# Starting the expert blocks one step earlier, with two expert units swapped and the weight splits moved

## The chip, the cores and the metric

The kernel runs on 1 core of one Trainium2 chip. The metric is device microseconds of one execution. The core has a matrix engine (PE, with its weight loads shown apart as PEld), a vector engine (DVE), a scalar engine for activations (ACT), GpSimd (POOL) and a queue engine that issues transfers (SP). Each engine works through its own instructions in the order in which they are written; engines wait for one another by semaphores.

## What is computed

The input `x` is 32 sequences of 32 time steps with 128 features, and `cond` gives 128 numbers per sequence. Four layers are added onto `x`, one after the other:

```
x = x + rnn0(x, cond)        # h_t = tanh(x_t Wx0 + b0 + h_{t-1} Wh0), 32 steps
x = x + rnn1(x, cond)        # the same with its own weights, on the new x
x = x + moe(x, cond)         # gate over 4 experts, best two kept, plus one shared expert
x = x + out(x, cond)         # x times a 128x128 weight, scaled per sequence
# one expert e:  gelu(x @ up[e] + b1[e]) @ down[e] + b2[e],  up 128x512, down 512x128
# expert 1 is masked out for t in 10..19, expert 2 for t in 0..9
```

The gate of the third layer needs means over all 32 time steps of the second recurrence's result, so it is known only after both recurrences; the products of an expert need only the time steps that they read.

## The kernel before, in words

Features stand on the 128 partitions, and a column is one (time step, sequence) pair, 32 columns to a time step. One table-like loop `for s in range(ALL_STEPS)` is written out on PE, ACT and DVE alike, so a **step** `s` is a place in the order of each engine, not a time.

In steps 0 to 37 the two recurrences run. Step `s` holds the matmul of the first recurrence for t = s (line 724) and, six steps later (`LAG`), that of the second for t = s - 6 (line 736). ACT answers each with a tanh (lines 320 and 324), which the next step's matmul of that recurrence waits for. Every fourth step (s divisible by 4 for the first, s - 6 divisible by 4 for the second recurrence) a matmul of the inputs for four time steps is added (lines 701 and 713); some of the first ones are placed by `WX0_STEP` and `WX1_STEP`. All these stand on even steps from step 10 on. Up to step 14 PE also does matmuls whose result nobody reads (`keep_warm`, line 665), one each in steps 8, 10, 12 and 14.

The expert work is cut into 12 **units** (`UNITS`): an expert and a stretch of time steps. A unit has four **blocks**, one for each 128 of the 512 hidden features. Block k does an `up(k)` on PE, a gelu on ACT (line 334), and three blocks later (`AHEAD`) a `down(k)`. `slot(s)` says what a step holds: from `FILL0` on, every second step begins with an up, the steps between them hold the down. Units 0 and 1 are plain: one f32 matmul for an up (line 757) and a down (line 782). The others are done in two halves of precision: three matmuls for an up (lines 759 to 761), three for a down (lines 786 to 788), on a high and a low part of weights, inputs and hidden values. DVE makes these parts: `split_up` and `split_down` (lines 393 to 402, four passes over 128x512 for an expert, placed by `SPLIT_STEP`), `x2_round` and `x2_rest` (lines 467 and 472, for one half of the 32 time steps, placed by `X2_SPLIT`) and `hidden_split` (lines 483 and 487; from block 15 on ACT makes the high part, line 339).

The order inside a step matters below. On PE: the recurrent matmuls, an input matmul, the unread matmul, then the up or the down (except that an input matmul without an entry in the two tables comes first in its step). On ACT: the tanh of the step, then the gelu of the step's up, so that the gelu of step s stands ahead of the tanh of step s + 1.

```
def slot(s):
    k, half = (s - FILL0) // 2, (s - FILL0) % 2
    return (k if s >= FILL0 and half == 0 and k < BLOCKS else None,
            k - AHEAD if half == 1 and 0 <= k - AHEAD < BLOCKS else None)
```

An up of a unit that is not plain waits for the split of its expert's weights and for the split of the half of x2 that it reads (`x2_ready`, line 472). A routed unit whose last down stands ahead of the gate's weights (`end_step(u) < GATE_END`) is early: ACT copies its result to `y_sb` (line 345) and POOL weights and adds it later. The others are late: DVE weights them (line 519) and POOL adds them.

Of the kernel before, what the change touches and what calls it, by code (L numbers as in the profile page):

```python
# [5 lines left out]
B, T, D, H, E = 32, 32, 128, 512, 4  # L6
N = B * T
P = 128
NB = H // P
HEAD, WRIST = T // 3, 2 * (T // 3)  # L10
# [3 lines left out]
SHARED = E  # L14


LAG = 6
STEPS = T + LAG
G = 4
FILL0 = LAG + 5  # L20
AHEAD = 3

UNITS = [
    (SHARED, 0, 4), (0, 0, 8), (SHARED, 4, 16), (3, 0, 16), (SHARED, 16, T), (1, 0, HEAD),
    (0, 8, 24), (3, 16, T), (2, HEAD, 26), (1, WRIST, T), (0, 24, T), (2, 26, T),
]
LAST = len(UNITS) - 1
# [2 lines left out]

ALL_STEPS = FILL0 + 2 * (BLOCKS + AHEAD)
GATE_STEP = STEPS + 1
# [8 lines left out]
WEIGHT_ORDER = [SHARED, 0, 3, 1, 2]  # L43

X_CHUNKS = [(0, 1, 0, None), (1, 2, 1, 1), (2, 4, 2, 3), (4, 8, 0, 4)]
SPLIT_ORDER = [SHARED, 3, 1, 0, 2]
SPLIT_STEP = {SHARED: (11, 13), 3: (17, 20), 1: (25, 27), 0: (29, 31), 2: (32, 34)}
WX0_STEP = {1: 2, 2: 6, 3: 10, 4: 14}
WX1_STEP = {0: 5, 1: 9, 2: 12}


X2_SPLIT = [LAG + 16, LAG + 32]


WARM_START, WARM_WAIT = 7, 2
# [12 lines left out]
def build(nc, x, cond, wx0, wh0, b0, wx1, wh1, b1, gate_w, gate_b, time_w, time_b,  # L68
# [4 lines left out]
    with ctx:  # L73
        def sb(name, shape, dt=f32):
            return ctx.enter_context(nc.sbuf_tensor(name, shape, dt))
# [26 lines left out]
        hid = sb("hid", [P, HB, H])  # L102
        hid_hi = sb("hid_hi", [P, HB, H], f32r)
        hid_lo = sb("hid_lo", [P, HB, H], f32r)
        y_sb = sb("y_sb", [P, 2, H])
        mix = sb("mix", [P, N])
        wy = sb("wy", [P, 2, H])
        LAST_TILE = GROUPS[-1][0]
# [78 lines left out]
        def end_step(u):  # L187
            return FILL0 + 2 * (u * NB + NB - 1 + AHEAD) + 1

        early_units = [u for u in routed_units if end_step(u) < GATE_END]  # L190
        late_units = [u for u in routed_units if end_step(u) >= GATE_END]
        weight_rank = {e: i for i, e in enumerate(SPLIT_ORDER)}

# [9 lines left out]
# [4 lines that stand above are left out]
# [104 lines left out]
        def _(act):  # L311
# [37 lines left out]
            for s in range(ALL_STEPS):  # L349
                if s < STEPS:  # L350
                    recurrent(s)
                if s == 0:
                    nc.scalar.activation(sig[:, 0, :], condT, ACT.Tanh, scale=0.5).then_inc(sig_tanh, 1)
                if s == FILL0:
                    act.wait_ge(bias_col_ready, 1)
# [12 lines left out]
        def _(dve):  # L368
# [22 lines left out]
            def split_up(e):  # L391
                dve.wait_ge(up_in[e], 16)
                nc.vector.tensor_copy(up_hi[:, e, :], up_raw[:, e, :]).then_inc(up_top, 1)
                dve.wait_ge(up_top, weight_rank[e] + 1)
                nc.vector.tensor_tensor(up_lo[:, e, :], up_raw[:, e, :], up_hi[:, e, :].bitcast(f32),
                                        ALU.subtract).then_inc(up_ready, 1)

            def split_down(e):
                dve.wait_ge(dn_in[e], 16)
                nc.vector.tensor_copy(dn_hi[:, e, :, :], dn_raw[:, e, :, :]).then_inc(dn_top, 1)  # L400
                dve.wait_ge(dn_top, weight_rank[e] + 1)
                nc.vector.tensor_tensor(dn_lo[:, e, :, :], dn_raw[:, e, :, :], dn_hi[:, e, :, :].bitcast(f32),
                                        ALU.subtract).then_inc(dn_ready, 1)
# [60 lines left out]
            def x2_round(h):  # L464
                cols = slice(h * N // 2, (h + 1) * N // 2)
                dve.wait_ge(x2_sum, (h + 1) * T // (2 * G))
                nc.vector.tensor_copy(x2_hi[:, cols], x2T[:, cols]).then_inc(x2_top, 1)

            def x2_rest(h):
                cols = slice(h * N // 2, (h + 1) * N // 2)  # L470
                dve.wait_ge(x2_top, h + 1)
                nc.vector.tensor_tensor(x2_lo[:, cols], x2T[:, cols], x2_hi[:, cols].bitcast(f32),
                                        ALU.subtract).then_inc(x2_ready, 1)
# [129 lines left out]
            for s in range(ALL_STEPS):  # L603
# [24 lines left out]
                for h in range(2):  # L628
                    if s == X2_SPLIT[h]:
                        x2_round(h)  # L630
                    if s == X2_SPLIT[h] + 1:
                        x2_rest(h)
                for e in SPLIT_ORDER:
                    if SPLIT_STEP[e][0] == s:
                        split_up(e)
                    if SPLIT_STEP[e][1] == s:
                        split_down(e)
# [24 lines left out]
        def _(pe):  # L662
# [162 lines left out]
            for s in range(ALL_STEPS):  # L825
# [23 lines left out]
                if s == DEMOD_STEP:  # L849
                    pe.wait_ge(demod_in, 2)  # L850
                    nc.tensor.matmul(y_ps[1][:, 0:D], ys_sq[:].rearrange("p t b -> p (t b)"), w3_sq[:],
                                     start=True, stop=True).then_inc(demod_ps, 1)
                if s == FILL0:
                    pe.wait_ge(bias_col_ready, 1)
# [42 lines left out]
```

## Time and profile before

| | us |
|---|---|
| median of 3 runs (93.28 to 104.7) | 93.46 |
| the profiled execution | 93.77 |
| its span, first to last instruction | 91.9 |
| PE busy in it | 84.8 (92%) |
| DVE busy | 62.1 (68%) |
| ACT busy | 59.0 (64%) |
| POOL busy | 17.0 (19%) |

The mean granted PE clock is 0.995 of full speed. The profiled execution is 1.9 us longer than its span; what lies around the span is not part of the trace. A duration of a matmul in the trace includes its way through the array, so matmuls that follow one another overlap in the trace, and what one costs PE is the time from its start to the start of the next. For ACT and DVE likewise the distance between two starts is a little shorter than the duration. "Idle before" in square brackets at the end of a row is the time in which the engine did nothing ahead of that instruction, and what ended it.

### The profile page before, as it was taken

How to read it: one execution, taken by the hardware profiler on the slowest of the kernel's cores; microseconds unless marked ns; L12 is line 12 of the kernel's file. 1: busy time of each engine (PE TensorE's matmuls, PEld its weight loads, DVE VectorE, ACT ScalarE, POOL GpSimd, SP SyncE). 2: the span in 40 equal slices, each digit the busy share in tenths (PEclk: the TensorE clock that was granted, in tenths of full speed). 3: DMA queues.
4: the chain of work that ended last, by engine and by line, in shares of the span. 5: the costliest groups of instructions: out<-in, count | busy, mean ns of one | idle time of the engine just before them, and what ended most of it. 6: DMA issues, size and time to landing. Idle time of an engine off the chain costs nothing.

```text
span 91.9 us, 1557 instructions
## 1 busy us (share of the span) xinstructions
PE 84.8 (92%) x494; PEld 70.5 (77%) x494; DVE 62.1 (68%) x164; ACT 59.0 (64%) x146; POOL 17.0 (19%) x30
## 2 busy tenths in 40 slices
PE   5999999999999999999799999999999999999800
PEld 1366889789999996878488898888888889999600
DVE  0022624999967999999985889674663848659820
ACT  0513466677776776555579989798988999923000
POOL 5870000000000000000000000199250233770000
PEclk9999999999999999999999999999999999999997
DMA  0585899300000000000000000000000000000221
GB/s 10 161 207 145 273 302 345 96 0 0 0 7 0 0 7 0 0 0 0 0 0 0 0 0 7 0 0 0 0 0 0 4 0 0 0 11 13 78 85 52
DMA packets 6246, 4.14 MB, mean 45 GB/s; under 512 B 515, under 2 KB 5566, under 8 KB 6238
## 3 DMA queue, kind: packets, MB, share of 16 engines
q1 hardware_dynamic: 5862, 3.82, 14.2%
q0 software_dynamic: 192, 0.14, 0.6%
q10 hardware_dynamic: 184, 0.08, 0.3%
q8 instruction: 4, 0.07, 0.3%
q14 instruction: 4, 0.03, 0.1%
HBM read 3.52 MB, written 0.52 MB: 44 GB/s over the span
## 4 chain that ended last, share of the span: by engine, by line
PE 89%; ACT 3%; DVE 1%; issue 1%; DVEq 0%
PE hid_ps L759 9%; PE y_ps L786 8%; PE hid_ps L761 8%; PE hid_ps L760 8%; PE y_ps L788 8%; PE y_ps L787 8%; PE y_ps L665 7%; PE rnn_ps L736 6%; PE rnn_ps L724 5%; PE hid_ps L757 5%; PE y_ps L782 4%; PE hid_ps L724 2%; PE rnn_ps L713 2%; ACT hid L334 2%; PE rnn_ps L701 2%; PE rnn_ps L799 1%
## 5 line engine op out<-in xcount | busy, mean ns | idle before, releaser
L487 DVE TENSOR_TENSOR hid_lo<-hid_ps,hid_hi 128x512 fp32r<-128x512 f32 (+3 forms) x29 | 17.5, 606 | 10.0 <-ACT hid_hi L339 9.5
L334 ACT ACTIVATE hid_ps<-hid_ps,bias_col 128x512 f32<-128x512 f32 (+3 forms) x29 | 17.3, 595 | 4.1 <-PE hid_ps L761 2.8
L339 ACT ACTIVATE hid_hi<-hid_ps 128x512 fp32r<-128x512 f32 (+3 forms) x29 | 15.4, 532 | 0.9
L759 PE MATMUL hid_ps<-x_hi,up_hi 128*128 128x512 f32 (+3 forms) x36 | 13.6, 378 | 0.7 <-issue 0.7
L786 PE MATMUL y_ps<-hid_hi,dn_hi 128*128 128x512 f32 (+3 forms) x36 | 13.6, 377 | 0.0
L334 ACT ACTIVATE hid<-hid_ps,bias_col 128x128 f32<-128x128 f32 (+4 forms) x19 | 9.4, 496 | 5.9 <-PE hid_ps L757 2.9
L761 PE MATMUL hid_ps<-x_hi,up_lo 128*128 128x512 f32 (+3 forms) x36 | 13.0, 360 | 0.0
L760 PE MATMUL hid_ps<-x_lo,up_hi 128*128 128x512 f32 (+3 forms) x36 | 13.0, 360 | 0.0
L787 PE MATMUL y_ps<-hid_hi,dn_lo 128*128 128x512 f32 (+3 forms) x36 | 12.9, 358 | 0.0
L788 PE MATMUL y_ps<-hid_lo,dn_hi 128*128 128x512 f32 (+3 forms) x36 | 12.9, 358 | 0.0
L320 ACT ACTIVATE h<-rnn_ps,cond_col 128x32 f32<-128x32 f32 x24 | 6.8, 285 | 7.7 <-PE rnn_ps L724 7.7
L736 PE MATMUL rnn_ps<-h,wh_sb 128*128 128x32 f32 x56 | 10.4, 268 | 0.4 <-ACT h L324 0.4
L285 POOL TENSOR_TENSOR w_ys<-w_bc,ysT 128x32 f32<-128x32 f32 x1 | 0.3, 257 | 53.1 <-DVE w_bc L656 53.1
L736 PEld LDWEIGHTS rnn_ps<-h,wh_sb 128*128 128x128 f32 x56 | 8.5, 190 | 1.5 <-ACT h L324 1.2
L724 PEld LDWEIGHTS rnn_ps<-h,wh_sb 128*128 128x128 f32 x48 | 7.6, 189 | 2.1 <-ACT h L320 1.3
L665 PE MATMUL y_ps<-warm_src 128*128 128x512 bf16 x20 | 8.1, 491 | 1.1 <-DVE warm_src L369 1.1
L324 ACT ACTIVATE h<-rnn_ps,cond_col 128x32 f32<-128x32 f32 x28 | 8.0, 286 | 1.3 <-PE rnn_ps L736 1.2
L724 PE MATMUL rnn_ps<-h,wh_sb 128*128 128x32 f32 x48 | 8.6, 261 | 0.2 <-ACT h L320 0.2
L759 PEld LDWEIGHTS hid_ps<-x_hi,up_hi 128*128 128x128 f32 x36 | 6.8, 188 | 2.0 <-issue 1.1
L280 POOL TENSOR_TENSOR mix<-mix,wy 128x512 f32<-128x512 f32 (+2 forms) x5 | 5.8, 1151 | 10.5 <-DVE wy L519 7.3
L761 PEld LDWEIGHTS hid_ps<-x_hi,up_lo 128*128 128x128 f32 x36 | 6.8, 188 | 0.9
L788 PEld LDWEIGHTS y_ps<-hid_lo,dn_hi 128*128 128x128 f32 x36 | 6.8, 188 | 0.9
(142 smaller groups left out, 145.8 us busy)
## 6 DMA issues: line engine op xcount, KB each, us to landing
up_raw<-in_L_cond_ew SPq DMA_DIRECT2D x4, 256.0 KB, 5.9
dn_raw<-in_L_cond_ew SPq DMA_DIRECT2D x4, 256.0 KB, 5.8
out<-o_sb SPq DMA_DIRECT2D x7, 64.0 KB
x_tok<-in_x SPq DMA_DIRECT2D x4, 96.0 KB, 2.9
up_raw<-in_L_cond_sw SPq DMA_DIRECT2D x1, 256.0 KB, 2.7
dn_raw<-in_L_cond_sw SPq DMA_DIRECT2D x1, 256.0 KB, 3.1
x_tok<-in_x SPq DMA_DIRECT2D x2, 64.0 KB
wh_sb<-in_L_cond_Wh SPq DMA_DIRECT2D x2, 64.0 KB, 2.9
```

What stands on the lines that cost most here:

```text
L334: nc.scalar.activation(gelu_out(k, n), hid_ps[k % HPS][:, 0:n], ACT.Gelu_apprx_tanh, bias=bias_col[:, e * NB + j:e * NB + j + 1]).then_inc ...
L339: nc.scalar.activation(hid_hi[:, k % HB, 0:n], gelu_out(k, n), ACT.Identity).then_inc(hid_top_act, 1)
L487: nc.vector.tensor_tensor(hid_lo[:, k % HB, 0:n], gelu_out(k, n), hid_hi[:, k % HB, 0:n].bitcast(f32), ALU.subtract).then_inc(hid_ready, 1)
L665: nc.tensor.matmul(into[:].rearrange("p (r c) -> p r c", c=P), warm_src[:], warm_src[:].rearrange("p (r c) -> p r c", r=1).broadcast_to([P ...
L724: nc.tensor.matmul(rnn_view(0, t)[:, t % G, :], wh0_sb[:], h1[:, t, :], start=False, stop=True, skip_group_check=True).then_inc(pre1_ready, 1)
L736: nc.tensor.matmul(rnn_view(1, t)[:, t % G, :], wh1_sb[:], h2[:, t, :], start=False, stop=True, skip_group_check=True).then_inc(pre2_ready, 1)
L759: nc.tensor.matmul(o, up_hi[:, e, w], x2_hi[:, c0:c0 + n], start=True, stop=False)
L760: nc.tensor.matmul(o, up_hi[:, e, w], x2_lo[:, c0:c0 + n], start=False, stop=False)
L761: nc.tensor.matmul(o, up_lo[:, e, w], x2_hi[:, c0:c0 + n], start=False, stop=True).then_inc(hid_mm, 1)
L786: nc.tensor.matmul(o, dn_hi[:, e, j, :], h_hi, start=j == 0, stop=False)
L787: nc.tensor.matmul(o, dn_lo[:, e, j, :], h_hi, start=False, stop=False)
L788: last = nc.tensor.matmul(o, dn_hi[:, e, j, :], h_lo, start=False, stop=j == NB - 1)
```

## The change

`FILL0` goes from 11 to 10, so every up and every down moves one step earlier: ups now stand on even steps and downs on odd ones, the other way round from before, and the loop has one step less in all. The unit of expert 1 (t below 10) and the shared unit (t 16 to 32) change places. Expert 1's unit so becomes an early one, for which `y_sb` gets a third buffer. The weight splits are placed at other steps, in another order, and the split of the second half of x2 four steps later.

```
-FILL0 = LAG + 5
+FILL0 = LAG + 4
...
-    (SHARED, 0, 4), (0, 0, 8), (SHARED, 4, 16), (3, 0, 16), (SHARED, 16, T), (1, 0, HEAD),
+    (SHARED, 0, 4), (0, 0, 8), (SHARED, 4, 16), (3, 0, 16), (1, 0, HEAD), (SHARED, 16, T),
...
-SPLIT_ORDER = [SHARED, 3, 1, 0, 2]
-SPLIT_STEP = {SHARED: (11, 13), 3: (17, 20), 1: (25, 27), 0: (29, 31), 2: (32, 34)}
+SPLIT_ORDER = [SHARED, 3, 0, 1, 2]
+SPLIT_STEP = {SHARED: (8, 10), 3: (12, 17), 0: (20, 24), 1: (26, 28), 2: (31, 34)}
...
-X2_SPLIT = [LAG + 16, LAG + 32]
+X2_SPLIT = [LAG + 16, LAG + 36]
...
-        y_sb = sb("y_sb", [P, 2, H])
+        y_sb = sb("y_sb", [P, 3, H])
```

PE, steps 10 to 12, before. L724 and L736 are the recurrent matmuls, L701 and L713 the input matmuls, L665 the unread one, L757 an up:

```order
L724 MATMUL rnn_ps<-h,wh_sb 128x32
L736 MATMUL hid_ps<-h,wh_sb 128x32
L701 MATMUL hid_ps<-xT,wx_sb 128x128
L665 MATMUL y_ps<-warm_src 128x512
L724 MATMUL rnn_ps<-h,wh_sb 128x32
L736 MATMUL hid_ps<-h,wh_sb 128x32
L757 MATMUL hid_ps<-x2T,up_raw 128x128
L724 MATMUL hid_ps<-h,wh_sb 128x32
L736 MATMUL hid_ps<-h,wh_sb 128x32
L713 MATMUL rnn_ps<-x1T,wx_sb 128x128
L665 MATMUL y_ps<-warm_src 128x512
```

The same three steps now:

```order
L724 MATMUL rnn_ps<-h,wh_sb 128x32
L736 MATMUL hid_ps<-h,wh_sb 128x32
L701 MATMUL hid_ps<-xT,wx_sb 128x128
L665 MATMUL y_ps<-warm_src 128x512
L757 MATMUL hid_ps<-x2T,up_raw 128x128
L724 MATMUL rnn_ps<-h,wh_sb 128x32
L736 MATMUL hid_ps<-h,wh_sb 128x32
L724 MATMUL hid_ps<-h,wh_sb 128x32
L736 MATMUL hid_ps<-h,wh_sb 128x32
L713 MATMUL rnn_ps<-x1T,wx_sb 128x128
L665 MATMUL y_ps<-warm_src 128x512
L757 MATMUL hid_ps<-x2T,up_raw 128x128
```

The first up went from the end of step 11 to the end of step 10, behind the input matmul and the unread one; step 11 keeps only the two recurrent matmuls. ACT's first gelu (L334) moves with it, here steps 10 to 12 of ACT now:

```order
L320 ACTIVATE h<-rnn_ps,cond_col 128x32
L324 ACTIVATE h<-hid_ps,cond_col 128x32
L334 ACTIVATE hid<-hid_ps,bias_col 128x128
L320 ACTIVATE h<-rnn_ps,cond_col 128x32
L324 ACTIVATE h<-hid_ps,cond_col 128x32
L320 ACTIVATE h<-hid_ps,cond_col 128x32
L324 ACTIVATE h<-hid_ps,cond_col 128x32
L334 ACTIVATE hid<-hid_ps,bias_col 128x128
```

Before, the gelu stood one step later, behind the two tanh of step 11. On DVE, around steps 38 to 44, the split of the second half of x2 (L467 and L472) moves behind other work; a piece of the difference, where L535 to L538 are the gate's sums, L494 a shared unit's result and L487 a hidden split:

```order
-L467 CAST x_hi<-x2T 128x512
 L535 TENSOR_TENSOR agg<-sums 128x32
 L536 TENSOR_TENSOR agg<-sums 128x32
 L538 TENSOR_TENSOR agg<-agg,sums 128x32
+L494 SCALAR_TENSOR_TENSOR mix<-y_ps,bias_col,x2T 128x384
+L487 TENSOR_TENSOR hid_lo<-hid_ps,hid_hi 128x512
+L467 CAST x_hi<-x2T 128x512
+L487 TENSOR_TENSOR hid_lo<-hid_ps,hid_hi 128x320
 L472 TENSOR_TENSOR x_lo<-x2T,x_hi 128x512
```

The unit that reads this half has moved four blocks later too.

## Rows read from the trace of the kernel before

**Rows 1.** Busy us by stretch, with counts: PE, PEld, DVE, ACT, POOL; clock, DMA.

```profile
48.00:52.00 4.00, 4.00 (x20) 3.33 (x19) 2.64 (x11) 3.89 (x9) 0.00 (x0) 1.00 0.00 0
```

**Rows 2.** Timeline of PE, steps 10 to 16: start us, us, line, tile, form, count.

```profile
13.72 0.41 PE L724 MATMUL rnn_ps<-h,wh_sb 128*128 128x32 f32 x2
...
14.19 0.47 PE L701 MATMUL hid_ps<-xT,wx_sb 128*128 128x128 f32 x2
14.49 0.38 PE L665 MATMUL y_ps<-warm_src 128*128 128x512 bf16 x1
14.71 0.30 PE L724 MATMUL rnn_ps<-h,wh_sb 128*128 128x32 f32 x2
...
16.38 0.30 PE L724 MATMUL hid_ps<-h,wh_sb 128*128 128x32 f32 x2
...
16.74 0.47 PE L757 MATMUL hid_ps<-x2T,up_raw 128*128 128x128 f32 x2
17.06 0.41 PE L724 MATMUL hid_ps<-h,wh_sb 128*128 128x32 f32 x2
...
19.08 0.41 PE L724 MATMUL rnn_ps<-h,wh_sb 128*128 128x32 f32 x2
```

**Rows 3.** Timeline of PE, steps 21, 22, 27 and 35 to 39.

```profile
24.02 0.68 PE L757 MATMUL hid_ps<-x2T,up_raw 128*128 128x256 f32 x2
24.54 0.30 PE L724 MATMUL rnn_ps<-h,wh_sb 128*128 128x32 f32 x2
...
25.12 0.47 PE L782 MATMUL y_ps<-hid,dn_raw 128*128 128x128 f32 x2
...
29.78 0.42 PE L759 MATMUL hid_ps<-x_hi,up_hi 128*128 128x384 f32 x1
...
30.40 0.38 PE L701 MATMUL rnn_ps<-xT,wx_sb 128*128 128x128 f32 x2
...
37.69 0.48 PE L759 MATMUL hid_ps<-x_hi,up_hi 128*128 128x512 f32 x1
...
38.48 0.30 PE L736 MATMUL rnn_ps<-h,wh_sb 128*128 128x32 f32 x2
...
39.60 0.41 PE L736 MATMUL rnn_ps<-h,wh_sb 128*128 128x32 f32 x2 [0.20 <-ACT h L324]
...
40.62 0.34 PE L786 MATMUL y_ps<-hid_hi,dn_hi 128*128 128x384 f32 x1
...
41.15 0.40 PE L759 MATMUL hid_ps<-x_hi,up_hi 128*128 128x512 f32 x1
```

**Rows 4.** Timeline of ACT: a gelu of each width, and what starts behind it.

```profile
17.25 0.37 ACT L334 ACTIVATE hid<-hid_ps,bias_col 128x128 f32<-128x128 f32 x1
17.51 0.28 ACT L320 ACTIVATE h<-hid_ps,cond_col 128x32 f32<-128x32 f32 x1
...
24.74 0.47 ACT L334 ACTIVATE hid<-hid_ps,bias_col 128x256 f32<-128x256 f32 x1 [0.23 <-PE hid_ps L757]
25.11 0.28 ACT L320 ACTIVATE h<-rnn_ps,cond_col 128x32 f32<-128x32 f32 x1
...
30.60 0.58 ACT L334 ACTIVATE hid<-hid_ps,bias_col 128x384 f32<-128x384 f32 x1 [0.33 <-PE hid_ps L761]
31.08 0.28 ACT L320 ACTIVATE h<-rnn_ps,cond_col 128x32 f32<-128x32 f32 x1
...
38.68 0.69 ACT L334 ACTIVATE hid<-hid_ps,bias_col 128x512 f32<-128x512 f32 x1 [0.50 <-PE hid_ps L761]
39.27 0.28 ACT L324 ACTIVATE h<-rnn_ps,cond_col 128x32 f32<-128x32 f32 x1
```

**Rows 5.** Timeline of PE, the gap ahead of block 16.

```profile
43.52 0.40 PE L788 MATMUL y_ps<-hid_lo,dn_hi 128*128 128x512 f32 x1
44.59 0.48 PE L759 MATMUL hid_ps<-x_hi,up_hi 128*128 128x512 f32 x1 [0.67 <-issue]
```

**Rows 6.** Timeline of DVE, the last pass of the split of x2.

```profile
43.80 0.68 DVE L472 TENSOR_TENSOR x_lo<-x2T,x_hi 128x512 fp32r<-128x512 f32 x1
```

## The prediction, made before the result was known

> **What bounds the kernel now.** I read the busy time by stretch first. Once both recurrences are over PE is busy without a break and runs at the full granted clock [rows 1], so from there on only fewer or earlier matmuls would shorten the run. Two places are different. In steps 10 to 37 the order is dictated by two recurrences, and PE has work to fill in between; there I read PE's timeline step by step [rows 2, 3] beside ACT's [rows 4]. And ahead of block 16 PE stands still once [rows 5]. So the sum has two terms: what the move of every block by one step does to steps 10 to 37, and what the swap and the later split do to that gap.
>
> **How long a step can be.** A step has two lower limits. The first is PE's own work, read as distances between starts. Two recurrent matmuls take 0.47 us when they come out of a wait or behind something short (13.72 to 14.19) and 0.36 us otherwise (16.38 to 16.74); an input matmul takes 0.30 (14.19 to 14.49), the unread matmul 0.22 (to 14.71), an up of 128 columns 0.32 (16.74 to 17.06) [rows 2]. An up of 256 columns takes 0.52 (24.02 to 24.54), the two recurrent matmuls with an input matmul between them 0.58 (24.54 to 25.12), an up of 384 columns 0.62 (29.78 to 30.40), one of 512 columns 0.79 (37.69 to 38.48), a down of 384 columns 0.53 (40.62 to 41.15) [rows 3].
>
> The second limit is the way through ACT: the next recurrent matmul waits for a tanh, and if an up has just been done, its gelu stands ahead of that tanh. From the start of the up to the start of the gelu it is 0.51, 0.72, 0.82 and 0.99 us for 128, 256, 384 and 512 columns, and the tanh starts 0.26, 0.37, 0.48 and 0.59 us after the gelu [rows 2 to 4]. The recurrent matmul starts 0.33 us after its tanh: 39.27 to 39.60, with PE idle for 0.20 [rows 3, 4]. Counted from the recurrent matmul that stands right behind the up (so less the up's own length), the way is 0.51 + 0.26 + 0.33 - 0.32 = 0.78 us for 128 columns, and in the same way 0.90, 1.01 and 1.12 us for the others. **The step behind an up cannot be shorter than that.**
>
> Before, the step behind an up is an even one, and the even steps carry the input matmuls, the unread ones and the downs. Step 12, for one, has 0.47 + 0.30 + 0.22 us of PE work, more than 0.78, and nothing waits: two pairs of steps take 13.72 to 17.06, that is 1.67 each [rows 2]. Now the ups stand on the even steps as well, and the steps behind them are left with two recurrent matmuls and a small down, or none.
>
> **First term, steps 10 to 37, pair by pair.** Pairs 10/11 and 12/13: 0.47 + 0.30 + 0.22 + 0.32 = 1.31 for the even step, and 0.78 for the odd one, where PE has work for 0.36: 2.09 against 1.67, +0.42 each. Pair 14/15 took 2.02 (17.06 to 19.08) because the gate's small matmul stands in it; the same reasoning gives 2.34, counting that matmul at 0.25 since 0.10 of the old pair was a matmul out of a wait: +0.32. Together +1.16.
>
> From 19.08, where step 16 starts, to the up of block 14 at 41.15 it took 22.07 us [rows 2, 3]. Both kernels have done the same blocks by that point. Now: 16/17 takes 0.47 + 0.32 + 0.78 = 1.57. Pairs 18/19 and 22/23 take (0.58 + 0.10) + 0.52 + 0.90, and then 0.30 for an input matmul, which itself waits for the last tanh, so 2.40 each. Pairs 20/21 and 24/25 take 0.36 + 0.52 + 0.90 = 1.78 each. Pair 26/27: 0.68 + 0.62 + 1.01 + 0.30 = 2.61. Pair 28/29: 0.36 + 0.62 + 1.01 = 1.99. Pair 30/31: 0.68 + 0.62 + 1.21 = 2.51, since the first matmul of step 32 belongs to the second recurrence, whose tanh comes about 0.2 after the other. From step 32 only the second recurrence runs, at half a pair's matmul time: 32/33 takes 0.24 + 0.62 + 1.01 + 0.30 = 2.17, 34/35 takes 0.18 + 0.79 + 1.12 = 2.09, and 36/37, whose odd step ends with no tanh that PE would wait for, 0.24 + 0.79 + 0.18 + 0.53 = 1.74. The sum is 23.04 against 22.07, +0.97, although the down of block 10 (0.53) now lies within step 37 and no longer behind it. **First term: 1.16 + 0.97 = +2.1 us.**
>
> Its bounds: twelve odd steps carry the wait. If each return through ACT is 0.1 us quicker than the rows I took, the term is +0.9. If each odd step also pays 0.04 more, it is +2.6. I take 2.1, as the waits of rows 3 are of this very kind.
>
> On these distances the Trainium skill has a price of its own: "ScalarE: Activation LUTs", "What ACT_TABLE_LOAD costs", gives an activation with a bias operand about 0.28 us plus 0.83 ns per column, less 0.09 when they follow one another, by which the four gelus are estimated at 0.29, 0.40, 0.51 and 0.61 us from start to start. By that page each odd step would be about 0.03 longer, some 0.4 us in all; the rows here are shorter, and the sum goes by them.
>
> **Second term, the gap.** Block 16 belonged to the shared unit for t 16 to 32 and waited for the second half of x2, whose last pass on DVE runs from 43.80 to 44.48 [rows 6]; PE's last matmul before starts at 43.52, the next at 44.59 [rows 5]. 1.07 less the 0.26 of one matmul (a third of 0.79 [rows 3]) is 0.81, and some 0.1 for a start out of a wait. Now blocks 16 to 19 are expert 1's, which read only the first half, and the shared unit comes with block 20, eight steps later, the x2 split four steps later. DVE also loses one expert's split from this stretch. **Second term: -0.9 us**, between 0 (DVE late for another reason) and -1.0.
>
> **What costs nothing.** The shared expert's split in steps 8 and 10 now stands on DVE ahead of the first x2 sum, which the up of block 0 waits for. DVE's passes over 512 columns are of at most 0.68 us [rows 6], and that up comes after an input and an unread matmul, so I count 0 to 0.2, inside the bound above. These weights are the first that SP asks for; no DMA is added or reordered. The other splits come far ahead of their users. Expert 1's unit takes one pass off DVE, and adds one copy to ACT and one multiplication to POOL; nobody waits for POOL's until the last groups of output. The last step that falls away removes no instruction: PE has the same matmuls as before.
>
> **Sum.** 93.77 + 2.1 - 0.9 = 95.0 us for the profiled execution. That one lies 0.31 above the median, so against 93.46 the forecast is **94.7 us**, +1.3%. With the bounds, 93.4 to 96.1. A difference under 2%, that is from 91.6 to 95.3 us, is about what a measurement of this kernel can't tell from no change.
>
> **Rivals.**
>
> *The steps are the limit and a step is saved.* If the tanh came back fast enough that odd steps cost only PE's work, the first term would be the down of block 10 moved into idle time, -0.53, and with -0.9 the result 92.0. For it: before, PE's steps of rows 2 show no idle time, so the limit could be lower than I read. Against it: the 0.20 us wait at 39.60, behind a gelu, is just the limit reached [rows 3, 4]. Chance 0.12.
>
> *ACT becomes the bound behind step 42* (slower than before by over 2%). ACT is busy for 3.89 of 4.00 us while it does two passes for each block of 512 columns [rows 1]. Blocks 20 to 23 are now such blocks and meet the 320-column downs of expert 1. PE needs for such a pair about 0.69 + 0.43 = 1.13 us (an estimate, by columns from the 0.79 less 0.1 for the start), where a pair of 512 took it 1.39; ACT at 3.89 of 4.00 needs some 1.2 to 1.35, and the added copy to `y_sb`, about a gelu's 0.5. That is 0.1 to 0.2 for each of four blocks and 0.5: 0.9 to 1.3 in all. It decides once the lead of three blocks, about 1 us of spare time, is used up; then the result is 95.4 to 96.0. Chance 0.14.
>
> *The gap only moves.* DVE is late for block 20 or a hidden split, and 0.9 us are lost somewhere between blocks 16 and 23: 95.6. DVE's 2.64 of 4.00 us in rows 1 speak against it, its split passes one behind the other for it. Chance 0.10.
>
> *PE's clock falls.* The odd steps leave PE idle for about 0.4 in 2.1 us, where it had no idle time. In the rows the clock is 1.00 [rows 1]. If steps 10 to 15 ran at 1.2 instead of 2.4 GHz, the work of a pair would be 3.34 instead of a length of 2.09: +3.7 in three pairs, 98.4. The Trainium skill, "TensorE: Matmul & The Clock Gate", Part 1, says that the clock is gated to half when the engine has been idle. By that rule, were the idle time enough, this would follow. Chance 0.04.
>
> **How the numbers follow.** The forecast has 0.60, the rivals 0.12, 0.14, 0.10 and 0.04. Slower by over 2%: all of ACT's (0.14) and the clock's (0.04), half of the moved gap's (0.05), since 95.6 lies close to the bound, and 0.05 of the forecast's own upper end, 0.28 together. Faster by over 2%: a third of the first rival, 0.04. Within 2%: 0.68. The range 92.6 to 96.0 leaves out most of the first rival (0.09), the clock's (0.04) and the ends of the two slow ones (0.07). The forecast alone has 93.4 to 95.6.
>
> **What would show it.** In the changed profile, step 11 and step 13 of PE should each show 0.4 us of idle time that a tanh (line 320) ends, and ACT a gelu of line 334 right ahead of that tanh; the up of block 14 should start near 43.3 instead of 41.15; there should be no idle time ahead of block 16, and from there to the end the same distances as before. If pairs 10/11 and 12/13 come out at 1.7 instead of 2.1 us the first term is wrong; if PE waits again between blocks 16 and 24, the second is.

## The result, and the profile after

The changed kernel is **slower**: 1.0267 times the kernel before, 95% interval 1.0173 to 1.0361. Two of its four executions ran at a lower granted clock, which is why the plain median is 101.25 us; such executions are left out of every ratio, median and comparison here and below. The other two took 96.12 and 96.01 us, against 93.28, 93.46 and 93.97 before on the same chip. That it is slower is clear of the noise; whether by more than 2% is not, as the interval begins at 1.0173. The forecast was 94.7 us with a range to 96.0, so the time lies just outside it, on the slow side. The profiled execution took 96.12 us. The top of its page (span, busy time by engine, PE's busy tenths):

```profile
span 94.2 us, 1558 instructions
PE 86.5 (92%) x494; PEld 70.6 (75%) x494; DVE 62.1 (66%) x163; ACT 58.8 (62%) x147; POOL 17.9 (19%) x31
PE   5999998889999999999999999999999999999900
```

The seventh to ninth figures of PE's line, 14.1 to 21.2 us, have fallen from 9 to 8: that is where the first pairs stand that the forecast made longer. The rest of this text cuts the span at two instructions that both kernels have, the first matmul of step 10 and the up of block 14:

| us | step 10 starts | step 10 to up of block 14 | from there to the end of the span | both together |
|---|---|---|---|---|
| before | 13.72 | 27.43 | 50.75 | 78.18 |
| changed | 14.07 | 29.95 | 50.18 | 80.13 |
| forecast, changed | 13.72 | 29.56 | 49.85 | 79.41 |

So the +2.30 us of span are +0.35 ahead of step 10, +2.52 in the pairs, and -0.57 behind them. The end of the span is known to 0.1 us only, so figures of the last two columns hold to about 0.05.

**The pairs.** PE's timeline, steps 10 to 14 of the changed kernel (start us, us, line, tile, form, count, idle time and what ended it), to be held against [rows 2]:

```profile
14.85 0.38 PE L665 MATMUL y_ps<-warm_src 128*128 128x512 bf16 x1
15.19 0.46 PE L757 MATMUL hid_ps<-x2T,up_raw 128*128 128x128 f32 x2
15.48 0.31 PE L724 MATMUL rnn_ps<-h,wh_sb 128*128 128x32 f32 x2
...
16.34 0.41 PE L724 MATMUL hid_ps<-h,wh_sb 128*128 128x32 f32 x2 [0.33 <-ACT h L320]
...
17.33 0.38 PE L757 MATMUL hid_ps<-x2T,up_raw 128*128 128x128 f32 x2
17.55 0.31 PE L724 MATMUL hid_ps<-h,wh_sb 128*128 128x32 f32 x2
...
18.34 0.41 PE L724 MATMUL hid_ps<-h,wh_sb 128*128 128x32 f32 x2 [0.27 <-ACT h L320]
```

ACT's timeline at the first of these waits:

```profile
15.74 0.37 ACT L334 ACTIVATE hid<-hid_ps,bias_col 128x128 f32<-128x128 f32 x1 [0.71 <-PE hid_ps L757]
16.01 0.28 ACT L320 ACTIVATE h<-rnn_ps,cond_col 128x32 f32<-128x32 f32 x1
```

Steps 12 and 14 begin with a wait that a tanh ends, and ahead of that tanh stands the gelu of the up. Step 13 lasts 17.55 to 18.34, 0.79 us. PE's timeline around step 19, which ends with the input matmul of step 20:

```profile
23.49 0.30 PE L724 MATMUL rnn_ps<-h,wh_sb 128*128 128x32 f32 x2
...
24.48 0.46 PE L701 MATMUL rnn_ps<-xT,wx_sb 128*128 128x128 f32 x2 [0.17 <-ACT h L320]
24.78 0.31 PE L724 MATMUL rnn_ps<-h,wh_sb 128*128 128x32 f32 x2
```

**Behind the pairs.** The gap of [rows 5] is gone: block 16 starts 0.24 us after the matmul ahead of it, the length of that matmul. But a wait stands at 58.69 that was not there before. PE's timeline at both places:

```profile
46.38 0.40 PE L788 MATMUL y_ps<-hid_lo,dn_hi 128*128 128x512 f32 x1
46.62 0.31 PE L759 MATMUL hid_ps<-x_hi,up_hi 128*128 128x320 f32 x1
...
58.06 0.40 PE L761 MATMUL hid_ps<-x_hi,up_lo 128*128 128x512 f32 x1
58.69 0.50 PE L786 MATMUL y_ps<-hid_hi,dn_hi 128*128 128x512 f32 x1 [0.23 <-DVE hid_lo L487]
```

From 58.06 to 58.69 is 0.63 us where such a matmul costs 0.23, so 0.40 are lost. It is the down of block 22, behind the up of block 25: PE waits between blocks 16 and 24 again, which the prediction had named as the sign that its second term is wrong. ACT's timeline ahead of it, with the gate's tanh (L362) and the two copies to `y_sb` (L345):

```profile
50.58 0.44 ACT L339 ACTIVATE hid_hi<-hid_ps 128x320 fp32r<-128x320 f32 x1
51.58 0.21 ACT L362 ACTIVATE gt<-gt 32x4 f32<-32x4 f32 x1 [0.57 <-DVE gt L547]
51.69 0.67 ACT L345 ACTIVATE y_sb<-y_ps,bias_col 128x512 f32<-128x512 f32 x1
52.26 0.46 ACT L334 ACTIVATE hid_ps<-hid_ps,bias_col 128x320 f32<-128x320 f32 x1
...
56.65 0.52 ACT L345 ACTIVATE y_sb<-y_ps,bias_col 128x320 f32<-128x320 f32 x1
```

DVE's timeline at the hidden split that PE then waits for, with the gate's weights (L575 to L583) ahead of it:

```profile
56.05 0.69 DVE L487 TENSOR_TENSOR hid_lo<-hid_ps,hid_hi 128x512 fp32r<-128x512 f32 x1
56.66 0.13 DVE L575 TENSOR_REDUCE gt<-gt 32x1 f32<-32x4 f32 x1
...
57.75 0.28 DVE L583 TENSOR_TENSOR w_diag<-ident,gt 32x128 f32<-32x128 f32 x1
57.97 1.27 DVE L487 TENSOR_TENSOR hid_lo<-hid_ps,hid_hi 128x512 fp32r<-128x512 f32 x2
```

ACT stands still for 0.57 us because the gate's logits are late on DVE, with a copy and a gelu queued behind the gate's tanh. From 51.58 on it has no pause, and the second copy, the one that the swap added, takes 0.40 of it (56.65 to the next start at 57.05). The hidden split then meets 1.3 us of small gate instructions on DVE (56.66 to 57.97), and PE runs out of finished blocks.

### The profile page after: what moved, and what is told of

Same layout as the page of the kernel before. It is cut to its first block, busy times and chain, and to the rows that moved or that the text cites. A ratio compares the mean times of both kernels' runs of the same rounds, so it can differ in the third digit from the quotient of the medians.

```text
span 94.2 us, 1558 instructions
## 1 busy us (share of the span) xinstructions
PE 86.5 (92%) x494; PEld 70.6 (75%) x494; DVE 62.1 (66%) x163; ACT 58.8 (62%) x147; POOL 17.9 (19%) x31
## 3 DMA queue, kind: packets, MB, share of 16 engines
q1 hardware_dynamic: 5862, 3.82, 14.1%
## 4 chain that ended last, share of the span: by engine, by line
PE 70%; DVE 11%; ACT 9%; issue 5%; DVEq 0%; ACTq 0%
PE y_ps L665 7%; PE y_ps L786 5%; PE hid_ps L759 5%; PE hid_ps L757 5%; PE hid_ps L761 5%; PE hid_ps L760 5%; PE y_ps L788 5%; PE y_ps L787 5%; PE rnn_ps L736 5%; PE rnn_ps L724 5%; ACT hid L334 5%; DVE hid_lo L487 4%; PE y_ps L782 3%; PE rnn_ps L701 3%; PE rnn_ps L713 2%
## 5 line engine op out<-in xcount | busy, mean ns | idle before, releaser
L487 DVE TENSOR_TENSOR hid_lo<-hid_ps,hid_hi 128x512 fp32r<-128x512 f32 (+3 forms) x29 | 17.5, 606 | 9.8 <-ACT hid_hi L339 9.2
L334 ACT ACTIVATE hid_ps<-hid_ps,bias_col 128x512 f32<-128x512 f32 (+3 forms) x29 | 17.2, 594 | 3.1 <-PE hid_ps L761 1.8
L334 ACT ACTIVATE hid<-hid_ps,bias_col 128x128 f32<-128x128 f32 (+4 forms) x19 | 9.4, 496 | 7.8 <-PE hid_ps L757 4.9
L736 PE MATMUL rnn_ps<-h,wh_sb 128*128 128x32 f32 x56 | 10.3, 266 | 0.3 <-ACT h L324 0.2
L724 PEld LDWEIGHTS rnn_ps<-h,wh_sb 128*128 128x128 f32 x48 | 8.0, 195 | 2.7 <-ACT h L320 2.3
L736 PEld LDWEIGHTS rnn_ps<-h,wh_sb 128*128 128x128 f32 x56 | 8.6, 191 | 1.3 <-ACT h L324 1.1
L665 PE MATMUL y_ps<-warm_src 128*128 128x512 bf16 x20 | 8.4, 510 | 1.1 <-DVE warm_src L369 1.1
L724 PE MATMUL rnn_ps<-h,wh_sb 128*128 128x32 f32 x48 | 8.6, 262 | 0.3 <-ACT h L320 0.3
L786 PEld LDWEIGHTS y_ps<-hid_hi,dn_hi 128*128 128x128 f32 x36 | 6.8, 189 | 1.7 <-DVE hid_lo L487 0.9
L760 PEld LDWEIGHTS hid_ps<-x_lo,up_hi 128*128 128x128 f32 x36 | 6.8, 188 | 0.8
```

What stands on the lines that cost most here:

```text
L334: nc.scalar.activation(gelu_out(k, n), hid_ps[k % HPS][:, 0:n], ACT.Gelu_apprx_tanh, bias=bias_col[:, e * NB + j:e * NB + j + 1]).then_inc ...
L487: nc.vector.tensor_tensor(hid_lo[:, k % HB, 0:n], gelu_out(k, n), hid_hi[:, k % HB, 0:n].bitcast(f32), ALU.subtract).then_inc(hid_ready, 1)
L665: nc.tensor.matmul(into[:].rearrange("p (r c) -> p r c", c=P), warm_src[:], warm_src[:].rearrange("p (r c) -> p r c", r=1).broadcast_to([P ...
L724: nc.tensor.matmul(rnn_view(0, t)[:, t % G, :], wh0_sb[:], h1[:, t, :], start=False, stop=True, skip_group_check=True).then_inc(pre1_ready, 1)
L736: nc.tensor.matmul(rnn_view(1, t)[:, t % G, :], wh1_sb[:], h2[:, t, :], start=False, stop=True, skip_group_check=True).then_inc(pre2_ready, 1)
L760: nc.tensor.matmul(o, up_hi[:, e, w], x2_lo[:, c0:c0 + n], start=False, stop=False)
```

## The experiments

In all of them the table's cuts are read from the run's own profile; the ratio is to the kernel before, timed beside it on the same chip. Kernels that are alike up to the up of block 14 agree there to 0.01 us (29.95 and 29.96, 26.40 and 26.41).

| us | step 10 starts | to up of block 14 | to the end | both | ratio, 95% interval |
|---|---|---|---|---|---|
| before plus step earlier | 14.04 | 29.77 | 52.59 | 82.36 | 1.048 [1.041, 1.055] |
| changed, no swap | 14.12 | 29.97 | 52.41 | 82.38 | 1.051 [1.046, 1.056] |
| before plus new split places | 14.11 | 27.63 | 50.26 | 77.89 | 0.997 [0.993, 1.001] |
| changed, step not earlier | 14.34 | 27.66 | 49.70 | 77.36 | 0.996 [0.993, 1.000] |
| the same, gelus behind | 13.46 | 27.05 | 50.39 | 77.44 | 0.998 [0.994, 1.001] |
| changed, gate tanh later | 13.90 | 29.96 | 49.84 | 79.80 | 1.024 [1.016, 1.031] |
| changed, inputs on odd steps | 13.15 | 28.64 | 50.21 | 78.85 | 1.009 [1.006, 1.013] |
| changed, gelus behind | 14.08 | 27.48 | 50.74 | 78.22 | 1.002 [0.999, 1.006] |
| both of these | 13.34 | 26.40 | 50.46 | 76.86 | 0.987 [0.983, 0.991] |
| both, and gate tanh later | 13.21 | 26.41 | 49.98 | 76.39 | 0.980 [0.976, 0.984] |

**The step alone.** The kernel before with one line changed.

```
-FILL0 = LAG + 5
+FILL0 = LAG + 4
```

> The kernel before with FILL0 = 10 and nothing else of the change. Theory (the steps behind an up are too empty): steps 10 to 37 get about 2.4 us longer, as in the changed kernel, the gap ahead of block 16 stays at about 0.8, so 95.5 to 96.3 us against 93.4. Rival (the loss lies in the swap and the splits, behind step 38): no more than 0.5 us from before, 93.0 to 93.9.

97.91 us, more than expected. The pairs cost nearly what they cost in the changed kernel (+2.34 against +2.52), but the gap ahead of block 16, instead of staying, grew from 0.81 to 2.25 us.

**The change without the step.**

```
-FILL0 = LAG + 4
+FILL0 = LAG + 5
```

> The changed kernel with FILL0 = 11 again: swap, third buffer, weight splits and x2 split of the change, but no shift. Theory: the gap ahead of block 16 goes (-0.8) and some of it comes back as a wait for a hidden split around block 22, so -0.3 to -0.9 against before, 92.5 to 93.1 us. Rival (swap and splits cost the time): 95 to 96 us.

93.27 us, hardly to be told from no change; in the profile it is 0.82 less than before from step 10 to the end, and PE waits for nothing behind step 38 up to the last output. So the loss belongs to the step earlier, and the rest of the change wins about 1 us behind block 14 (49.70 against 50.75) where the steps stand as before. About half of that, 0.49, is from the places of the weight splits, as the run of these alone shows below (50.26); the swap with the later split of x2 adds 0.56.

**Input and unread matmuls moved to the odd steps**, so that PE has work in them; the shared split goes from steps 8 and 10 to 9 and 10.

```
-SPLIT_STEP = {SHARED: (8, 10), 3: (12, 17), 0: (20, 24), 1: (26, 28), 2: (31, 34)}
-WX0_STEP = {1: 2, 2: 6, 3: 10, 4: 14}
-WX1_STEP = {0: 5, 1: 9, 2: 12}
+SPLIT_STEP = {SHARED: (9, 10), 3: (12, 17), 0: (20, 24), 1: (26, 28), 2: (31, 34)}
+WX0_STEP = {1: 2, 2: 6, 3: 11, 4: 15}
+WX1_STEP = {0: 5, 1: 9, 2: 13}
...
-WARM_STEP = [2, 2, 1, 1, 0, 1, 0, 0, 1, 0, 1, 0, 1, 0, 1, 0]
+WARM_STEP = [2, 2, 1, 1, 0, 1, 0, 0, 1, 0, 0, 1, 0, 1, 0, 1]
```

> The changed kernel with the input matmuls of steps 10, 12 and 14 and the unread matmuls of these steps one step later, on the odd steps, and the shared expert's first weight split one step later so that the first x2 sum stands ahead of it. Theory: steps 10 to 15 take 1.7, 1.7 and about 2.0 us again, 1.2 to 1.4 us less, so 94.6 to 95.0 us against 96.06. Rival (PE's total work sets the length, where an instruction stands is all the same): no change, 96 us.

The three pairs 10/11 to 14/15 took 6.64 us in the changed kernel (14.07 to 20.71) and take 5.40 here (13.15 to 18.55), 1.24 less, and the stretch from step 16 to the up of block 14 hardly changes (23.31 to 23.24); to the end of the span it is 1.28 less. The time, 94.32 us, is a little under the 94.6 expected, but this profile also reaches step 10 0.92 us earlier. PE's timeline of step 11 in this kernel:

```profile
14.09 0.31 PE L724 MATMUL rnn_ps<-h,wh_sb 128*128 128x32 f32 x2
...
14.45 0.47 PE L701 MATMUL hid_ps<-xT,wx_sb 128*128 128x128 f32 x2
14.76 0.38 PE L665 MATMUL y_ps<-warm_src 128*128 128x512 bf16 x1
14.97 0.38 PE L724 MATMUL hid_ps<-h,wh_sb 128*128 128x32 f32 x2
```

The step is as long as its matmuls (0.88) and no wait is left: the same way through ACT is there, and it is covered.

**The gelus behind the next step's tanh** on ACT, for steps up to 37. In this kernel and those that share the edit, lines of PE and DVE stand 2 further down (L726 for L724 and so on).

```
-                if slot(s)[0] is not None:
+                if s >= STEPS and slot(s)[0] is not None:
                     gelu(slot(s)[0])
+                if 1 <= s <= STEPS and slot(s - 1)[0] is not None:
+                    gelu(slot(s - 1)[0])
```

> The changed kernel with ACT's gelu of each step up to 37 behind the tanh of the next step and no longer ahead of it. Theory (the gelu ahead of the tanh makes the wait): the wait falls to matmul, tanh, matmul alone, 0.67 to 0.77 us, by 0 to 0.1 for blocks of 128 columns, 0.2 for 256, 0.1 to 0.3 for 384 and 512, so 1 to 1.8 us less, 94.3 to 95.1 us. Rival (the way through ACT is as long without the gelu, the odd steps just hold too little work): 95.8 to 96.2 us.

ACT's timeline at step 11 in this kernel:

```profile
15.89 0.29 ACT L320 ACTIVATE h<-rnn_ps,cond_col 128x32 f32<-128x32 f32 x1 [0.85 <-PE rnn_ps L726]
16.08 0.28 ACT L324 ACTIVATE h<-hid_ps,cond_col 128x32 f32<-128x32 f32 x1
16.25 0.37 ACT L334 ACTIVATE hid<-hid_ps,bias_col 128x128 f32<-128x128 f32 x1
```

Nothing else was edited, and the stretch to the up of block 14 fell from 29.95 to 27.48 us, by more than the 1 to 1.8 us expected and to the 27.43 of before. That the two agree is chance, as the cut at step 16 shows:

| us | steps 10 to 15 | step 16 to up of block 14 |
|---|---|---|
| before | 5.36 | 22.07 |
| changed | 6.64 | 23.31 |
| changed, inputs on odd steps | 5.40 | 23.24 |
| changed, gelus behind | 6.29 | 21.19 |
| changed, step not earlier | 5.60 | 22.06 |
| the same, gelus behind | 5.59 | 21.46 |

In steps 10 to 15 the gelus took only 0.35 of the 1.28 us of loss with them. The waits for a tanh are still there, 0.21 instead of 0.33 in this one:

```profile
16.23 0.41 PE L726 MATMUL hid_ps<-h,wh_sb 128*128 128x32 f32 x2 [0.21 <-ACT h L320]
```

What is lost there is mainly the empty step: the inputs on the odd steps, with the gelus as they were, took nearly all of it away. From step 16 on it is the gelu ahead of the tanh: 2.12 us went with it, 1.24 of them the loss and 0.88 more, most of which the same edit also wins where the step is not earlier (22.06 to 21.46). With the gelus behind everywhere, the step earlier alone still costs 0.43 us up to block 14 (27.48 against 27.05). 0.56 of the 2.47 us came back behind block 14, where PE now comes ahead of the gate's sums (a wait of 0.29 for `agg`) and of a hidden split (0.23 for `hid_lo`).

**The changed kernel again**, for the late start of step 10.

> The changed kernel once more, nothing altered. Theory: the 0.35 us by which its step 10 started later than before's (14.07 against 13.72 us) is chance of a run and not the change, since the two programs issue the same instructions up to there; then step 10 starts anywhere from 13.1 to 14.4 us in the profile, the time is 95.3 to 96.1 us and the ratio to the kernel before 1.017 to 1.025. From step 10 to the end of the span it takes 80.1 us again. Rival: the change itself delays the start; then step 10 stands near 14.07 again and the time near 96.0.

One execution can be compared, of 96.11 us. The profile is of another, whose granted clock is 1.00 up to step 10; it reaches step 10 at 13.43 us, where the first profile of the same kernel reached it at 14.07. PE's timeline at the start, first in the changed kernel's first profile:

```profile
4.65 1.03 PE L665 MATMUL y_ps<-warm_src 128*128 128x512 bf16 x2
5.48 0.64 PE L701 MATMUL rnn_ps<-xT,wx_sb 128*128 128x128 f32 x2
5.91 0.47 PE L724 MATMUL rnn_ps<-h,wh_sb 128*128 128x32 f32 x2
6.19 0.92 PE L665 MATMUL y_ps<-warm_src 128*128 128x512 bf16 x2
```

and in this second one:

```profile
4.57 0.60 PE L665 MATMUL y_ps<-warm_src 128*128 128x512 bf16 x2
5.01 0.38 PE L701 MATMUL rnn_ps<-xT,wx_sb 128*128 128x128 f32 x2
5.23 0.31 PE L724 MATMUL rnn_ps<-h,wh_sb 128*128 128x32 f32 x2
5.38 0.60 PE L665 MATMUL y_ps<-warm_src 128*128 128x512 bf16 x2
```

The same two unread matmuls and what follows them cost half as much. Over all sixteen profiles step 10 starts between 13.15 and 14.34 us: at 13.15 to 13.52 in the eight where the first two unread matmuls shown here take 0.44 to 0.51 us together, as in the second profile, and at 13.72 to 14.34 in the eight where they take 0.83, as in the first. So the pace of these early matmuls goes with the late start. That the start varies from run to run with one and the same program is shown; that the change has no part in it is not, since all three executions of the changed kernel that can be compared took 96.0 to 96.1 us. From here on the cuts count from step 10.

**The gate's tanh two steps later on ACT**, in the changed kernel.

```
-                if s == GATE_LOGITS + 3:
+                if s == GATE_LOGITS + 5:
```

> The changed kernel with the ScalarE tanh of the gate (L362) two steps later, at step t + 5 instead of t + 3. Theory: the 0.57 us for which ScalarE stands still for VectorE's gate logits, with the gelu of the hidden layer queued behind it, is what makes the hidden splits late six steps on; without it the 0.23 us wait of TensorE for hid_lo goes, with the slower restart behind it, and the time falls by 0.3 to 0.5 us. Rival: VectorE's own chain of gate weights ahead of the hidden split decides; then the wait stays and the time changes by 0.1 at most.

PE's wait for `hid_lo` is gone from the profile and the stretch behind block 14 takes 0.34 us less. So the 0.57 us for which ACT waited for DVE are what made the split late; DVE's gate chain alone, which is still there, is not enough. This rests on the profile: the executions, 95.37 to 96.47 us, are too far apart to show 0.3.

**Both repairs of the pairs together**, run twice.

> The changed kernel with both repairs: the gelus of steps up to 37 queued on ScalarE behind the next step's tanh, and the input and unread matmuls of steps 10, 12 and 14 moved to 11, 13 and 15 with the shared result's split at steps 9 and 10. Theory: each takes its own part of the loss away (the first 2.5 us in the pairs from step 10 to the up of block 14, the second 1.3 of the same), so both together save little more than the first alone, and the step earlier pays at last: 92.6 to 93.1 us. Rival: the time that is won ahead of the up of block 14 comes back as waits behind it, as it did with the gelus alone: 93.5 to 94.0 us.

> The version with both repairs of the pairs once more, to have its trace beside the one with the later gate tanh. Theory: step 10 to the up of block 14 takes 26.3 to 27.0 us (29.95 in the changed kernel, 27.43 before), from there to the end of the span 50.3 to 50.8 with a wait for agg and one for hid_lo; 92.3 to 92.7 us. Rival: the repairs overlap wholly, so that the stretch takes 27.5 as with the gelus alone, and what was won lies elsewhere.

92.43 and 92.65 us. The profile of the second shows 26.40 us for the pairs, 1.03 less than before, and behind them the two waits of the kernel with the gelus behind. With its waits covered, the step earlier does pay. What it pays by itself is less than 1.03, for the gelus behind win something without it too: against the next run, which has them and no step earlier, it is 0.65 us in the pairs (27.05) and 0.58 up to the end.

**The step not earlier, and the gelus behind.**

> The changed kernel with the first block at step 11 as before, and the gelus of steps up to 37 queued behind the next step's tanh. Theory: TensorE has some idle time for tanhs there also without the earlier step, and 0.5 to 1.0 us of it comes back: 92.4 to 92.9 us. Rival: with step 11 the input matmuls fall on the odd steps and cover the tanhs, so nothing is left to win: 93.2 to 93.6 us, as without the edit.

93.28 us, as without the edit (93.27). But not because nothing could be won: the pairs take 0.61 us less (27.05 against 27.66), and 0.69 come back behind block 14, where PE now waits for `hid_lo` at 52.62. The theory was right in the pairs and the rival in the sum.

**No swap**, but the step earlier and the new places of the weight splits.

```
-    (SHARED, 0, 4), (0, 0, 8), (SHARED, 4, 16), (3, 0, 16), (1, 0, HEAD), (SHARED, 16, T),
+    (SHARED, 0, 4), (0, 0, 8), (SHARED, 4, 16), (3, 0, 16), (SHARED, 16, T), (1, 0, HEAD),
...
-X2_SPLIT = [LAG + 16, LAG + 36]
+X2_SPLIT = [LAG + 16, LAG + 32]
```

> The changed kernel without the swap: expert 1's unit behind the shared unit again and the second half of x2 split at the earlier place, as before; the step earlier and the even weight splits stay. Theory: the gap ahead of block 16 comes from the split of x2, which cannot end earlier than the last tanh lets it, so it stays at 0.8 to 1.6 us, and the time is 96.6 to 97.6 us. Rival: the even splits alone remove it; then it is under 0.3 and the time 95.8 to 96.3.

The whole gap of the step alone is back, so the swap, with the later split of x2, removes it and the new places do not; its size was again underestimated. PE's timeline at the gap of this kernel:

```profile
46.45 0.40 PE L788 MATMUL y_ps<-hid_lo,dn_hi 128*128 128x512 f32 x1
48.93 0.47 PE L759 MATMUL hid_ps<-x_hi,up_hi 128*128 128x512 f32 x1 [2.08 <-issue]
```

DVE's timeline ahead of it:

```profile
44.26 0.43 DVE L483 CAST hid_hi<-hid 128x512 fp32r<-128x512 f32 x1 [0.99 <-PE y_ps L788]
44.72 0.69 DVE L487 TENSOR_TENSOR hid_lo<-hid,hid_hi 128x512 fp32r<-128x512 f32 x1
45.33 0.28 DVE L455 TENSOR_TENSOR x2T<-x1T,h 128x128 f32<-128x128 f32 x1
...
48.15 0.68 DVE L472 TENSOR_TENSOR x_lo<-x2T,x_hi 128x512 fp32r<-128x512 f32 x1
```

From the last x2 sum (L455) to the end of x_lo it takes 3.50 us, and before it was 3.50 as well (40.98 to [rows 6]), DVE work without a pause both times. DVE has idle time of 0.99 just ahead of it here, so more load on DVE is not why the gap grew. What changed is where the blocks stand against the recurrence: every block comes a step earlier and the last tanh does not. It starts at 44.12 here, 2.33 us ahead of the last matmul before the gap, and at 40.05 before, 3.47 us ahead of it [rows 5]. That is 1.14 of the 1.44 us by which the gap grew; the other 0.3 is the sum, which starts 1.21 instead of 0.93 us after its tanh because it stands behind the hidden split that waited until 44.26.

**Old places of the weight splits** in the changed kernel, run twice.

```
-SPLIT_ORDER = [SHARED, 3, 0, 1, 2]
-SPLIT_STEP = {SHARED: (8, 10), 3: (12, 17), 0: (20, 24), 1: (26, 28), 2: (31, 34)}
+SPLIT_ORDER = [SHARED, 3, 1, 0, 2]
+SPLIT_STEP = {SHARED: (11, 13), 3: (17, 20), 1: (25, 27), 0: (29, 31), 2: (32, 34)}
```

> The changed kernel with the weight splits at the places and in the order that they had before; the step earlier, the swap of the two units and the later split of x2 stay. Theory: it is the swap that takes the 2.25 us gap ahead of block 16 away (the gap that the step alone showed), so no idle time stands there; VectorE is late for hidden splits of blocks 12 to 14 by 0.3 to 1.0 us instead, since expert 2's splits end only just ahead of them: 96.0 to 97.0 us. Rival: it is the even splits that free VectorE; then the gap ahead of block 16 is still over 1 us and the time 97 us or more.

> The changed kernel with the weight splits at the places and in the order that they had before; the step earlier, the swap and the later split of x2 stay. Theory: the swap alone closes the gap, so the first matmul of block 16 starts less than 0.2 us late; VectorE is late for hidden splits of blocks 12 to 14 by 0.3 to 1.0 us, since expert 2's splits end only just ahead of them: 96.2 to 97.0 us. Rival: the places of the splits do not matter at all: 95.8 to 96.2 us, as the changed kernel.

The first run gave no time that can be compared. The second gave one: 96.0 us, as the changed kernel. That one number speaks for the rival, that the places do not matter there; without a trace of that execution, where DVE would have been late stays open.

**The new places alone**, in the kernel before (the same edit the other way round).

> The kernel before with the new places and order of the weight splits, and nothing else changed. Theory: its 0.81 us gap ahead of block 16 stays, since the split of x2 there follows the last tanh and not the weight splits: ratio to the kernel before 0.995 to 1.003. Rival: less work for VectorE late in the recurrences lets the split of x2 end earlier, and up to 0.8 us of the gap goes: ratio 0.991 to 0.994.

The time cannot be told from no change. The profile shows half of the gap gone, 0.56 us between the starts around it instead of 1.07:

```profile
44.12 0.40 PE L788 MATMUL y_ps<-hid_lo,dn_hi 128*128 128x512 f32 x1
44.68 0.47 PE L759 MATMUL hid_ps<-x_hi,up_hi 128*128 128x512 f32 x1 [0.17 <-issue]
```

and 0.20 us more in the pairs. So the weight splits had some part in the gap of the kernel before, though the theory gave them none. DVE's queue is where it lies: the last x2 sum starts 0.43 us after its tanh here (40.64 to 41.07), and 0.93 after it before (40.05 to 40.98), where a pass of a weight split (L402), started at 39.31, made DVE late for the hidden split ahead of the sum. That is 0.50 of the 0.51 us.

**The best version**: both repairs and the later gate tanh.

> The changed kernel with both repairs of the pairs (gelus up to step 37 behind the next step's tanh; input and unread matmuls of steps 10, 12 and 14 on 11, 13 and 15) and the gate's tanh two steps later on ScalarE. Theory: the later tanh also takes the waits for hid_lo out of this version; it then has no wait behind the up of block 14 over 0.3 us and takes 92.0 to 92.4 us, 0.2 to 0.5 under the version with both repairs alone. Rival: with the pairs shorter VectorE is late by itself for a hidden split, so the wait for hid_lo stays: 92.4 to 92.8, no difference.

91.89 us, a little under the range of the theory and 0.980 of the kernel before, against 0.987 for both repairs without the later tanh. What PE waited for in it (line, releaser: us in total, times, longest):

```profile
PE y_ps L667 <- DVE warm_src L371: 1.1, 1, 1.1
PE rnn_ps L865 <- DVE agg L540: 0.3, 1, 0.3
PE hid_ps L821 <- DVE last_wy_ys L512: 0.2, 1, 0.2
```

The wait for `hid_lo` went as in the changed kernel, and 0.48 us behind block 14 with it. No tanh is in the list any more.

## Why the prediction missed

**First term, +2.1: the mechanism held and the size was small, +2.52.** The waits stood where they were put, behind the gelus, and a step behind an up was as long as worked out: 0.79 to 0.80 us for 128 columns (0.78 forecast), 0.90 to 0.91 for 256 (0.90), 1.01 for 384 (1.01). The Trainium skill, "ScalarE: Activation LUTs", "What ACT_TABLE_LOAD costs", would have made each 0.03 longer; the rows were nearer. The other 0.39 us come from smaller things. Pair 10/11 took 2.27 instead of 2.09: the first up starts 0.12 late (15.19 instead of 15.07), since the x2 sum now stands behind the shared split on DVE, which the text had counted at 0 to 0.2 inside the bounds; and step 11, with 0.86, is 0.08 longer than its kind. The pairs whose odd step ends with an input matmul (18/19, 22/23, 26/27) took 0.08 to 0.10 more each, for such a matmul starts 0.99 us after the recurrent matmul behind the up (23.49 to 24.48), not 0.90. Pair 12/13 gave 0.09 back. All of this lies within the term's bounds of 0.9 to 2.6. But the experiments qualify the reason: from step 16 on the gelu ahead of the tanh is the loss, while in steps 10 to 15 it is mainly the empty step, which waits with the gelu out of the way too.

**Second term, -0.9: this is the step that failed in its mechanism.** Its size was -0.57, inside its bounds. The gap went, but "the same distances as before" from block 16 on did not hold, for the wait at 58.69. It is the rivals of ACT and of the moved gap in one small piece: ACT without a pause from 51.58 on, with the added copy, and DVE late for a hidden split. Without ACT's wait for the gate's logits the stretch comes out at -0.91. The text also took the two terms as independent and the gap as 0.81 us. The step earlier widens it to 2.25, so that the step earlier and the rest of the change are worth +4.18 and -0.82 apart and +1.95 together. That the -0.9 came as near as it did is luck: the swap removes the gap whatever its size.

**The start: put at nothing without a reason, +0.35.** The sum took step 10 to start at 13.72 as before. It varies with one and the same program, by more than this. With the 0.39 and the 0.33 it makes the 1.1 us between the 95.0 forecast for the profiled run and its 96.12; no one of the three would have taken the time out of the range.

**The rivals.** The clock's did not come: the granted clock is 1.00 from 14 to 44 us, its 2.4 GHz level, through the pairs with their idle time. A step was not saved in this kernel, but it is in the version with both repairs, 0.65 us in the pairs against the kernel with the gelus behind and no step earlier, near the 0.53 of the first rival's idea. Slower by over 2%, which the measured 1.0267 is though its interval is not wholly, had a chance of 0.28: 95.3 was that bound and the forecast's own upper end, with 0.05 on it, went to 95.6. Three costs of a third of a microsecond each, all of one sign, went past it.

## What to carry to other kernels

Where two chains meet step by step, price a move by the way round through the other engine, and put the work that covers it into the step that waits: here the same step earlier cost 2.3 us up to block 14 (29.95 against 27.66) or saved 0.65 (26.40 against 27.05), depending on the order of a gelu and a tanh and on where a few input matmuls stood. Where a repair brings back just the old time, look by stretch whether it undid the loss or won something else. Price each part of a change also with the other part missing; a wait that one part removes may be much longer once the other is in. Where an engine waits in order for a late small result, count what is queued behind it.

## What the runs showed of the hardware

The unread 512-column matmuls take about 0.42 us each in the first 4 to 6 us and 0.22 later, a factor of two, as between PE's two levels of 1.2 and 2.4 GHz, while the row of the granted clock shows 1.00 for 4.0 to 5.5 us in the three profiles read there, before and the two of the changed kernel. The change between the two paces came ahead of 4.6 us, near 5.5 or near 6.5 in these three, and step 10 comes 0.64 us apart in the two that are of one program. The Trainium skill, "TensorE: Matmul & The Clock Gate", Part 1, says that the same kernel has more or fewer slow matmuls at its start from run to run; these traces agree.
